# A relative-position bias read straight from a repeated table, a weight load moved later, and spare products in the waits at both ends of a four-layer attention kernel

## The chip, the cores and the metric

The kernel runs on one core of one Trainium2 chip. The metric is the device time of one execution in microseconds (us). A core has a matrix engine (TensorE, PE in the rows; PEld is its weight load), a vector engine (VectorE, DVE), a scalar engine (ScalarE, ACT), a general engine (GpSimd, POOL) and a sequencer that issues transfers (SyncE, SP). They run side by side and wait for each other on semaphores. TensorE writes to PSUM, the other data lie in SBUF.

## The reference

Sixteen items of 128 tokens by 256 features go through four layers. Layer 2 is the one whose bias is changed:

```python
x = _L0_xattn_ref(x, ctx, ctx, ...)       # 16 heads, one key/value head, window mask, gate, RMS norm
x = _L1_xattn_ref(x, ctx, idx, ...)       # each token looks at 3 neighbouring context rows (a gather)
x = _L2_xattn_ref(x, ctx, ...)            # self attention, then cross attention, 16 heads of 64
x = _L3_xattn_ref(x, ctx, mask, ...)      # a state-space block, then cross attention

# layer 2, both attentions
sim = jnp.einsum('bhnd,bhmd->bhnm', q, k)
sim = (sim + rel_pos_bias(rel_emb, n, m)) * SCALE     # bias[h, i, j] depends on j - i and the head alone
attn = jax.nn.softmax(sim, axis=-1)
out = jnp.einsum('bhnm,bhmd->bhnd', attn, v)
```

## The kernel before

Each item is 128 tokens on the 128 partitions, and each layer is a list of short stages (`kv0`, `l0_s0`, ..., `out1` for layers 0 and 1, `sa_...` and `ca_...` for layer 2, `m_...`, `kv3` to `c3_out` for layer 3). Four items are in work at a time, each in another layer. In the steady loop an order of the stages per engine (`ORDER`) is run for eleven turns. Ahead of the loop stands a filling (`HEAD`) and behind it a draining (`TAIL`). In both, a string per engine says which item-and-layer does its next stage. In the filling, `o` is item 0 in layers 0 and 1, `b` item 1 and `e` item 2 in the same layers, `a` item 0 in the self attention of layer 2, `c` item 0 in the cross attention. In the draining, `e`, `h` and `j` are the last three items in layer 3, `f` and `i` two of them in the cross attention. Every engine goes through its own string strictly in order, so a stage that waits holds all that stands behind it on that engine.

The bias of layer 2 is prepared once, in the filling. One product (L591) makes a row of 255 values for each of 32 heads (16 of each attention), VectorE scales it (L1155) and SP stores it to device memory (`bias_rows`, L523). SP waits for that and reads it back so that partition p holds the row shifted by p (L525): that is the bias with its rows in reverse order. Eight products with a reversed identity (stages `bias0` to `bias7`, L601, 512 columns each) turn it over into PSUM, and eight copies of VectorE (L1160) move it to `bias`. These sixteen stages are put between the stages of items 0 and 1. SP then loads the three weights of the self attention (L494), and only after them stores the keys and values of layer 1 for item 0 (`store_kv`, L471). GpSimd gathers three neighbouring rows per token from that store (L1528), and behind the gather, in its order, makes the norm of item 0 (`rms0`, L1501 and L1502), which `center0` needs.

A late group of nine weight loads follows when the context of item 0 is normalised. `c:ca_k`, the first keys of the cross attention, waits for the whole group. The output weights of the self attention are used by `a:sa_out`, which stands behind `c:ca_k` in TensorE's order.

`SPARE` names stages ahead of which TensorE does spare products whose result nobody reads: before, only for the last item in layer 3 (L916, 128 x 256, two instructions each). A product of 128 x 256 in this type is two instructions in the rows, as is one of 128 x 512.

Of the kernel before, what the change touches and what calls it, by code (L numbers as in the profile page):

```python
# [7 lines left out]
B, T, D = 16, 128, 256  # L8
# [29 lines left out]

_SETUP = [("buckets", 2 * T - 1), ("flip", P)]

# [41 lines left out]
def bias_constants():  # L82

    d = np.arange(2 * T - 1) - (T - 1)
    n = np.abs(d)
    far = 8 + sum((n * n >= 64 * 2 ** k).astype(int) for k in range(1, 8))
    bucket = 16 * (d >= 0) + np.where(n < 8, n, far)
    c = np.zeros((P, SETUP_W), np.float32)  # L90
    c[:BUCKETS, SETUP_AT["buckets"][0]:SETUP_AT["buckets"][1]] = np.arange(BUCKETS)[:, None] == bucket[None, :]
    c[:, SETUP_AT["flip"][0]:SETUP_AT["flip"][1]] = np.eye(P)[::-1]
    return c
# [16 lines left out]

FLIPS = 2 * 2 * HU * T // BANK
OPENING = PART1[:2] + ["bias_rows", "fold1"] + PART1[2:]
for _g, _stage in enumerate(("attn0", "gate0", "back0", "center0", "turn1", "near_q", "near_k", "turn_o1")):
    OPENING.insert(OPENING.index(_stage) + 1, f"bias{_g}")

# [11 lines left out]
HEAD = {  # L127
    "PE": "obooobobooboooobobobobooooboooobooobeeabbeabaaebaebeaecdeddadacdaedacecdcdeccdecececdecegigfihfgifghgihgifighfgifiihfffihgifgffhgihiihfhifif",
    "Activation": "oooboobobobobobbobobaeebaaebeedaecadadeacaddccededcceccdcefgfgifghgfiifhigfighgifihigfighhfhihfif",
    "DVE": "oobooboobobbboooooooooobooooobooeaeabebbeaebbbeabddadaaddedacdeccecceceeeedecihifhgifiifhgffigfggfgffifhffifhhffihiifiiigihf",  # L130
    "Pool": "oooboobobbaaebedadceeexdgfhifhffiiiih",
# [10 lines left out]
SPARE = {  # L142
    "drainingj": {"m_xbc": 2, "m_seg": 9, "m_xh": 1, "m_heads": 4, "hat3": 2, "q3": 1, "c3_p": 9, "c3_m": 1},
}


def merged(order, own, parts):
# [12 lines left out]

    "const_in", "w0_first", "w0_in", "w1_in", "wsa_in", "late_in",

    "prep_exp", "prep_done", "bias_ps", "bias_sb", "skewed_in",

# [23 lines left out]
def build(nc, tokT, ctx, idx, pad, cols, rows, consts, setup, rel, w0_q, w0_k, w0_v, w0_o, w0_g, w1_q, w1_kv, w1_o,  # L188
          wsa_q, wsa_kv, wsa_o, wca_q, wca_kv, wca_o, wm_in, wm_out, w3_q, w3_k, w3_v, w3_o, bias_rows, kv_rows, kv_rows2, out):
    with ExitStack() as stack:  # L190
# [110 lines left out]

        GW = 2 * 2 * HU * T
        skewed = A4[:, 0:GW]
        rows_at = A4[0:2 * H2, GW:GW + 2 * T - 1]
        set_at = A4[:, GW + 2 * T:GW + 2 * T + SETUP_W]
        rel_at = A4[0:BUCKETS, GW + 2 * T + SETUP_W:GW + 2 * T + SETUP_W + 2 * H2]

# [58 lines left out]
        CONSTS_IN = 6 * 16  # L366
        LATE_IN = 9 * 16

# [84 lines left out]
        def _(sp):  # L453
# [65 lines left out]
            for m in work1:  # L519
                for a in (0, EDGE + T):  # L520
                    sp.dma_start(m.kv_rows.ap()[a:a + EDGE], Q2["sa"][0:EDGE, 0:2 * D]).then_inc(sem["kv_out"], 16)
            sp.wait_ge(sem["bias_sb"], 1)
            sp.dma_start(bias_rows.ap(), rows_at).then_inc(sem["skewed_in"], 16)  # L523
            sp.wait_ge(sem["skewed_in"], 16)
            sp.dma_start(skewed.rearrange("p (h k) -> p h k", k=T),  # L525
                         bass.AP(tensor=bias_rows, offset=0, ap=[[1, P], [2 * T - 1, 2 * H2], [1, T]])).then_inc(
                             sem["skewed_in"], 16)
            weights("wsa_in", zip(W2["sa"], (wsa_q, wsa_kv, wsa_o)))
            store_kv(1)
# [9 lines left out]
            sp.wait_ge(sem["ctx_in"], 2 * 16)  # L539
            load_ctx(2)  # L540
            weights("late_in", zip(W2["ca"], (wca_q, wca_kv, wca_o)))
            weights("late_in", [(Wmi, wm_in), (Wmo, wm_out)])
# [17 lines left out]
        def _(pe):  # L560
# [27 lines left out]
            def bias_table(t):  # L588
# [3 lines left out]
                          stop=True).then_inc(sem["bias_ps"], 1)  # L592

            def bias_part(g):
                def run(t):
                    if g == 0:
                        pe.wait_ge(sem["skewed_in"], 2 * 16)
                    if g >= 2:
                        pe.wait_ge(sem["bias_sb"], g)
                    a = SETUP_AT["flip"]  # L600
                    pe.matmul((Pc, Pd)[g % 2], set_at[:, a[0]:a[1]], skewed[:, g * BANK:(g + 1) * BANK], start=True,  # L601
                              stop=True).then_inc(sem["bias_ps"], 1)
                return run


# [94 lines left out]
            def layer2(L):  # L700
# [19 lines left out]
                def queries(t):  # L720
                    S = set_of(t, L)
                    X = X2[S]
                    if L == "sa":
                        pe.wait_ge(sem["wsa_in"], 3 * 16)
# [61 lines left out]
                def project(t):  # L786
                    S = set_of(t, L)
                    X = X2[S]
                    need_unit(t, f"{L}_oT_sb", 1)
                    nk = M2 // P  # L790
                    product(X[:, 0:D], split(PA2[S], nk), rows_of(Wo, 0, D)).then_inc(sem[f"{L}_y"], 1)
# [103 lines left out]
            def project3(t):  # L895
# [4 lines left out]
            stages = {  # L900
                "bias_rows": [bias_table], **{f"bias{g}": [bias_part(g)] for g in range(FLIPS)},
                "kv0": [project0],
# [10 lines left out]
            def spare(where, name):  # L913

                for _ in range(SPARE.get(where, {}).get(name, 0)):
                    pe.matmul(Pa[:, 0:D], ident, cst[:, 0:D], start=True, stop=True)  # L916

# [191 lines left out]
        def _(dve):  # L1109
# [23 lines left out]
            for name in ("x2", "xa", "x4"):  # L1133
                dve.sem_inc(sem[name], 1)
            dve.memset(neg_half[:], -0.5)
            dve.memset(neg_one[:], -1.0)
# [19 lines left out]

            def bias_part(g):
                def run(t):
                    dve.wait_ge(sem["bias_ps"], g + 2)
                    dve.tensor_copy(bias[:, g // 4, g % 4 // 2, g % 2 * BANK:(g % 2 + 1) * BANK],  # L1160
                                    (Pc, Pd)[g % 2]).then_inc(sem["bias_sb"], 1)
                return run

            def held():
# [275 lines left out]
            def result3(t):  # L1440
# [5 lines left out]
            stages = {  # L1446
                "bias_rows": [bias_table], **{f"bias{g}": [bias_part(g)] for g in range(FLIPS)},
                "inputs": [inputs], "kv0": [project0],
# [236 lines left out]
```

## Time and profile before

| | |
|---|---|
| median of 3 runs | 1284.09 us |
| the three runs | 1284.09, 1281.96, 1287.12 us |
| span of the profiled execution, first to last instruction | 1284.9 us |
| TensorE busy | 1225.8 us, 95% of the span |
| VectorE, ScalarE, GpSimd busy | 883.1, 770.2, 332.6 us |
| chain that ended last | 89% of the span on TensorE |
| mean granted clock of TensorE | 0.985 of full |

The page has no time for the profiled execution but its span, so the sums are made against 1284.9 us; that lies 0.8 us above the median of the runs. The granted clock is the share of full speed (2.4 GHz) that TensorE was given; 0.50 is 1.2 GHz. The chain that ended last is read from the last instruction backwards, at each step to what released it.

### The profile page before, as it was taken

To read this page: it belongs to the slowest core of one execution; us is meant where nothing else is said; L and a number is where in the kernel's file an instruction comes from. 1 tells how busy PE (TensorE), PEld (TensorE's weight loads), DVE (VectorE), ACT (ScalarE), POOL (GpSimd) and SP (SyncE) were. 2 spreads that over 40 slices of the span, in tenths; PEclk is the share of its full clock that TensorE was granted. 3 is DMA by queue.
4 is the path that set the end of the run, shared out by engine and by line. 5 is a ranking of instruction groups with operands and counts; after the bars stand their busy time and mean duration, and the time that the engine had idled before them with its cause. 6 is when DMAs were issued, how large, how long until landed. Compare 5 with 4: busy or idle time off the path is not lost.

```text
span 1284.9 us, 27988 instructions
## 1 busy us (share of the span) xinstructions
PE 1225.8 (95%) x9644; PEld 988.3 (77%) x9644; DVE 883.1 (69%) x3414; ACT 770.2 (60%) x2658; POOL 332.6 (26%) x750
## 2 busy tenths in 40 slices
PE   5899899999999999999999999999999999999887
PEld 3568687788788787788788788878878787788665
DVE  4674667687686768678686867768676876836464
ACT  3447457565766756576775757576575655655533
POOL 2111441312314141222314131231414123112150
PEclk9899899999999999999999999999999999999899
DMA  7730001001010100001010100101010010000000
GB/s 219 290 120 13 34 2 43 13 11 44 0 49 4 49 4 25 28 8 45 0 49 4 44 9 8 45 0 49 4 49 4 16 37 34 5 6 1 9 1 13
DMA packets 28620, 44.67 MB, mean 35 GB/s; under 512 B 4716, under 2 KB 20620, under 8 KB 28056
## 3 DMA queue, kind: packets, MB, share of 16 engines
q1 hardware_dynamic: 26264, 31.42, 7.4%
q0 software_dynamic: 2304, 12.58, 2.7%
q8 instruction: 29, 0.48, 0.1%
q14 instruction: 23, 0.19, 0.0%
HBM read 37.64 MB, written 6.35 MB: 34 GB/s over the span
## 4 chain that ended last, share of the span: by engine, by line
PE 89%; DVE 5%; ACT 2%; issue 1%; DMA 1%; POOL 1%; SPq 0%; DVEq 0%; POOLq 0%
PE psum L574 57%; PE psum L568 11%; PE psum L759 5%; PE psum L782 4%; PE psum L625 3%; PE psum L821 2%; PE psum L876 1%; PE psum L836 1%; PE psum L647 1%; PE psum L916 1%; PE psum L677 1%; ACT A L938 1%; PE psum L891 1%; DVE A L1175 1%; ACT A L930 0%
## 5 line engine op out<-in xcount | busy, mean ns | idle before, releaser
L938 ACT ACTIVATE A<-A,small_ 128x128 f32<-128x128 f32 x640 | 248.5, 396 | 49.6 <-DVE small_ L1175 49.6
L930 ACT ACTIVATE A<-psum 128x512 f32<-128x512 f32 (+2 forms) x231 | 155.7, 700 | 173.7 <-PE psum L568 152.9
L568 PE MATMUL psum<-cst,A 128*128 128x128 f32 x888 | 131.5, 281 | 20.8 <-DVE A L1287 6.9
L568 PEld LDWEIGHTS psum<-cst,A 128*128 128x128 f32 x888 | 101.9, 143 | 43.8 <-issue 14.5
L938 ACT ACTIVATION_READ_ACCUMULATOR A<-A,small_ 128x1 f32 x640 | 125.0, 195 | 0.0
L1501 POOL TENSOR_SCALAR small_<-small_ 128x1 f32<-128x1 f32 x96 | 22.6, 236 | 370.1 <-DVE small_ L1189 203.7
L1175 DVE CUSTOM_DVE_ANT_0 A<-psum,cst 128x128 f32<-128x128 f32 x256 | 56.7, 287 | 66.6 <-PE psum L625 66.4
L1175 DVE CUSTOM_DVE_ANT_0 A<-psum,bias 128x128 f32<-128x128 f32 x264 | 58.4, 287 | 63.3 <-PE psum L759 63.3
L1185 DVE TENSOR_TENSOR A<-A,small_ 128x1024 f32<-128x1024 f32 x80 | 98.3, 1229 | 2.7
L938 ACT ACTIVATE sa_p<-sa_p,small_ 128x128 f32<-128x128 f32 x248 | 96.1, 398 | 4.3 <-DVE small_ L1175 4.3
L1366 DVE SCALAR_TENSOR_TENSOR A<-psum,half_cw,A 128x127 f32<-128x127 f32 (+2 forms) x270 | 70.7, 344 | 32.0 <-ACT A L1062 32.0
L1615 POOL TENSOR_TENSOR small_<-small_,neg_half 128x1 f32<-128x1 f32 x16 | 9.0, 565 | 316.8 <-DVE small_ L1408 316.8
L574 PEld LDWEIGHTS psum<-A,Wmi 128*128 128x128 f32 x600 | 69.3, 192 | 9.2 <-issue 9.1
L1175 DVE DVE_READ_ACCUMULATOR2_ANT small_<- 128x1 f32 x896 | 74.8, 83 | 0.1
L574 PE MATMUL psum<-A,Wmi 128*128 128x128 f32 x600 | 74.4, 279 | 0.0
L1502 POOL TENSOR_TENSOR small_<-small_,neg_half 128x1 f32<-128x1 f32 x96 | 59.2, 617 | 8.0
L946 ACT ACTIVATE A<-psum,col 128x128 f32<-128x128 f32 x94 | 38.0, 462 | 36.8 <-PE psum L568 36.7
L574 PE MATMUL psum<-A,Wcaq 128*128 128x128 f32 x480 | 56.3, 275 | 0.0
L574 PE MATMUL psum<-Wcao,A 128*128 128x256 f32 x240 | 56.2, 388 | 0.0
L574 PE MATMUL psum<-A,Wcakv 128*128 128x128 f32 x480 | 56.2, 275 | 0.0
L574 PEld LDWEIGHTS psum<-A,Wcaq 128*128 128x128 f32 x480 | 54.9, 192 | 0.5 <-ACT A L946 0.5
L574 PEld LDWEIGHTS psum<-A,Wcakv 128*128 128x128 f32 x480 | 54.8, 192 | 0.1
(314 smaller groups left out, 2886.8 us busy)
## 6 DMA issues: line engine op xcount, KB each, us to landing
kv_rows<-A SPq DMA_DIRECT2D x16, 256.0 KB
IN<-in_tokT SPq DMA_DIRECT2D x15, 256.0 KB, 2.6
A<-bias_rows SPq DMA_DIRECT2D x1, 2048.0 KB, 10.0
Wsakv<-in_wsa_kv SPq DMA_DIRECT2D x1, 2048.0 KB, 11.6
Wcakv<-in_wca_kv SPq DMA_DIRECT2D x1, 2048.0 KB, 12.8
ctx_end<-in_tokT SPq DMA_DIRECT2D x16, 128.0 KB, 2.2
out<-x_out SPq DMA_DIRECT2D x16, 128.0 KB, 1.7
IN<-in_ctx SPq DMA_DIRECT2D x15, 128.0 KB, 2.0
```

The source lines that it names most:

```text
L568: mm = pe.transpose(out[:, c * P:(c + 1) * P], src[:, c * P:(c + 1) * P], ident)
L574: mm = pe.matmul(out, lhs[k], rhs[k], start=(k == 0), stop=(k == len(lhs) - 1))
L625: mm = pe.matmul((m.Pa, m.Pb)[r], m.q0o[rows, w * T:(w + 1) * T], m.bk0[rows, :], start=True, stop=True)
L759: mm = pe.matmul(X[:, at:at + T], Q2[S][64 * e:64 * e + 64, a:a + T], K2[S][64 * e:64 * e + 64, a:a + T], start=True, stop=True)
L782: mm = pe.matmul(X[64 * e:64 * e + 64, at:at + T], V2[S][:, h * HD2:(h + 1) * HD2], (Q2, K2)[w][S][:, (4 * e + c) * T:(4 * e + c + 1) * T] ...
L930: return act.activation(out, in_, ACT.Copy)
L938: ins = act.activation(p[:, h * T:(h + 1) * T], p[:, h * T:(h + 1) * T], ACT.Exp, scale=-1.0, bias=sm(part, "nm", w * HU + h, w * HU + h + 1),
L946: ins = act.activation(out[:, k * T:(k + 1) * T], src[:, k * T:(k + 1) * T], ACT.Identity, bias=pc(shift, k), scale=pc(scale, k))
L1175: ins = dve.tensor_tensor_reduce(p[:, at], scores[:, at], extra(h), 1.0, TOP, ALU.add, ALU.min, sm(part_of(t, L), "nm", w * HU + h, w * HU ...
L1185: dve.tensor_tensor(heads(p), heads(p), each(rc, T), ALU.mult).then_inc(sem[f"{L}_probs"], 1)
L1366: ins = dve.scalar_tensor_tensor(to, m.P_4[:, c * T:(c + 1) * T - d], half_cw[:, c * TAPS + TAPS - 1 - d:c * TAPS + TAPS - d], to, ALU.mul ...
L1502: pool.tensor_tensor(out, t, neg_half[:, 0:1], ALU.pow).then_inc(sem[name], 1)
```

## The change

The reversed identity, the eight products and the eight copies go. `bias_rows` in device memory becomes sixteen copies of each head's row, written by one transfer whose source is repeated. Eight transfers of 16 partitions each read the bias in its right order into `bias`. VectorE waits for them ahead of item 0's first self-attention scores. The output weights of the self attention move to the head of the late group, and `a:sa_out` waits for that group. Spare products are put ahead of seven stages of the filling (on zeros, set by a VectorE memset at the start, into a PSUM bank that is not yet in use) and rearranged in the draining.

```diff
-_SETUP = [("buckets", 2 * T - 1), ("flip", P)]
+_SETUP = [("buckets", 2 * T - 1)]
...
-for _g, _stage in enumerate(("attn0", "gate0", "back0", "center0", "turn1", "near_q", "near_k", "turn_o1")):
-    OPENING.insert(OPENING.index(_stage) + 1, f"bias{_g}")
...
 SPARE = {
-    "drainingj": {"m_xbc": 2, "m_seg": 9, "m_xh": 1, "m_heads": 4, "hat3": 2, "q3": 1, "c3_p": 9, "c3_m": 1},
+    "fillingo": {"kv0": 8, "l0_s1": 4, "l0_p0": 4, "center0": 5, "turn_o1": 8},
+    "fillingb": {"kv0": 12, "l0_m1": 1},
+    "draininge": {"hat3": 1, "q3": 1, "c3_s": 1, "c3_p": 1},
+    "drainingj": {"m_dtz": 1, "m_seg": 9, "m_heads": 6, "kv3": 2, "c3_s": 2, "c3_p": 2},
+    "drainingh": {"m_seg": 9, "m_xh": 2, "q3": 1, "c3_p": 7},
 }
...
-        LATE_IN = 9 * 16
+        LATE_IN = 10 * 16
...
-            sp.dma_start(bias_rows.ap(), rows_at).then_inc(sem["skewed_in"], 16)
-            sp.wait_ge(sem["skewed_in"], 16)
-            sp.dma_start(skewed.rearrange("p (h k) -> p h k", k=T),
-                         bass.AP(tensor=bias_rows, offset=0, ap=[[1, P], [2 * T - 1, 2 * H2], [1, T]])).then_inc(
-                             sem["skewed_in"], 16)
-            weights("wsa_in", zip(W2["sa"], (wsa_q, wsa_kv, wsa_o)))
+            sp.dma_start(bias_rows.ap(), rows_at.unsqueeze(1).to_broadcast([2 * H2, WRAP, 2 * T - 1])).then_inc(sem["bias_in"], 16)
+            sp.wait_ge(sem["bias_in"], 16)
+            flat = bias[:].rearrange("p a w n -> p (a w) n").rearrange("p a (h k) -> p (a h) k", k=T)
+            for a in range(0, P, WRAP):
+                sp.dma_start(flat[a:a + WRAP], bass.AP(tensor=bias_rows, offset=T - 1 - a,
+                                                       ap=[[2 * T - 2, WRAP], [WRAP * (2 * T - 1), 2 * H2], [1, T]])).then_inc(
+                                                           sem["bias_in"], 16)
+            weights("wsa_in", [(W2["sa"][0], wsa_q), (W2["sa"][1], wsa_kv)])
...
+            weights("late_in", [(W2["sa"][2], wsa_o)])
             weights("late_in", zip(W2["ca"], (wca_q, wca_kv, wca_o)))
...
+                    if L == "sa":
+                        pe.wait_ge(sem["late_in"], LATE_IN)
...
+                n = SPARE.get(where, {}).get(name, 0)
+                if where == "fillingo" and name == "kv0":
+                    pe.wait_ge(sem["blank"], 1)
+                for _ in range(n):
+                    if where[:7] == "filling":
+                        pe.matmul(X2["sa"][:, 0:D], V2["sa"][:, 0:P], V2["sa"][:, 0:D], start=True, stop=True)
+                    else:
+                        pe.matmul(Pa[:, 0:D], ident, cst[:, 0:D], start=True, stop=True)
...
+            dve.memset(V2["sa"][:, 0:D], 0.0).then_inc(sem["blank"], 1)
...
+                if L == "sa" and w == 0 and t.first:
+                    dve.wait_ge(sem["bias_in"], 16 + P // WRAP * 16)
...
-    bias_rows = nc.dram_tensor("bias_rows", (2 * H2, 2 * T - 1), F32)
+    bias_rows = nc.dram_tensor("bias_rows", (2 * H2, WRAP, 2 * T - 1), F32)
```

`WRAP` is 16. With the sixteen stages gone from `OPENING`, their letters leave the strings of TensorE and VectorE; all other stages keep their order.

## Rows read from the trace of the kernel before

**Rows 1.** The page, part 2: busy tenths and granted clock in 40 slices.

```profile
PE   5899899999999999999999999999999999999887
PEclk9899899999999999999999999999999999999899
```

**Rows 2.** A stretch of the filling, TensorE: busy, granted clock, DMA share, GB/s.

```profile
64.00:66.00 2.00, 2.00 (x5) 0.50 1.07 370
```

**Rows 3.** The chain that ended last, filling: start us, us, what.

```profile
14.86 3.75 PE psum L574 x16
...
23.64 2.10 PE psum L625 x4
...
42.19 0.86 PE psum L601 x2
...
51.36 0.43 PE psum L677 x2
...
57.03 0.96 DVE A L1272
...
60.23 0.69 DVE bias L1160
...
65.16 1.72 PE psum L574 x4
```

**Rows 4.** Timeline of the filling; in brackets the engine's wait before, and its releaser.

```profile
14.86 1.19 PE L574 MATMUL psum<-A,W0k 128*128 128x128 f32 x4 [4.48 <-DMA A<-in_tokT]
...
23.64 2.08 PE L625 MATMUL psum<-A,IN 64*128 64x512 f32 x4 [2.04 <-DVE small_ L1175]
...
45.38 1.23 POOL L1528 DMA_INDIRECT A<-kv_rows,near_at  x1 [18.60 <-DMA kv_rows<-A]
...
62.76 0.69 PE L568 MATMUL psum<-cst,A 128*128 128x128 f32 x2 [3.73 <-DVE A L1287]
```

**Rows 5.** Transfers: KB each, median us from issue to landing.

```profile
IN<-in_tokT SPq DMA_DIRECT2D x15, 256.0 KB, 2.6
A<-bias_rows SPq DMA_DIRECT2D x1, 2048.0 KB, 10.0
...
W1kv<-in_w_kv SPq DMA_DIRECT2D x1, 512.0 KB, 5.0
...
bias_rows<-A SPq DMA_DIRECT2D x1, 31.9 KB, 1.5
```

**Rows 6.** The chain that ended last, draining.

```profile
1199.95 1.90 PE psum L568 x8
...
1232.58 3.59 PE psum L821 x4
...
1242.11 1.72 PE psum L821 x4
...
1271.05 5.27 PE psum L916 x18
1276.32 0.87 PE psum L568 x8
```

**Rows 7.** Timeline of the draining, TensorE.

```profile
1195.28 2.08 PE L574 MATMUL psum<-A,W3q 128*128 128x128 f32 x8 [0.90 <-ACT A L946]
...
1256.34 1.13 PE L574 MATMUL psum<-ctx_end,W3k 128*128 128x128 f32 x8 [0.33 <-issue]
...
1269.66 1.39 PE L568 MATMUL psum<-cst,A 128*128 128x128 f32 x8 [3.41 <-DVE A L1185]
```

**Rows 8.** Timeline of the draining, GpSimd and VectorE.

```profile
1239.03 1.90 POOL L1610 TENSOR_TENSOR sa_p<-cst,small_ 128x1024 f32<-128x1024 f32 x1 [0.21 <-POOLq L1485]
...
1239.18 2.82 DVE L1387 TENSOR_TENSOR A<-A 128x1024 f32<-128x1024 f32 x1
...
1270.89 1.23 DVE L1185 TENSOR_TENSOR sa_p<-sa_p,small_ 128x1024 f32<-128x1024 f32 x1
```

**Rows 9.** A stretch of the draining, TensorE: busy, granted clock.

```profile
1273.00:1274.00 1.00, 1.00 (x4) 0.64 0.00 0
```

More of the change, by code:

```diff
@@ L91, in bias_constants @@
     c[:BUCKETS, SETUP_AT["buckets"][0]:SETUP_AT["buckets"][1]] = np.arange(BUCKETS)[:, None] == bucket[None, :]
-    c[:, SETUP_AT["flip"][0]:SETUP_AT["flip"][1]] = np.eye(P)[::-1]
     return c
@@ L109 @@
 PARTS = {1: PART1, 2: PART2, 3: PART3, 4: PART4}
-FLIPS = 2 * 2 * HU * T // BANK
+WRAP = 16
 OPENING = PART1[:2] + ["bias_rows", "fold1"] + PART1[2:]
-for _g, _stage in enumerate(("attn0", "gate0", "back0", "center0", "turn1", "near_q", "near_k", "turn_o1")):
-    OPENING.insert(OPENING.index(_stage) + 1, f"bias{_g}")
 ORDER = {
@@ L127 @@
 HEAD = {
-    "PE": "obooobobooboooobobobobooooboooobooobeeabbeabaaebaebeaecdeddadacdaedacecdcdeccdecececdecegigfihfgifghgihgifighfgifiihfffihgifgffhgihiihfhifif",
+    "PE": "oboooboboobooobobbobooboboobeeabbeabaaebaebeaecdeddadacdaedacecdcdeccdecececdecegigfihfgifghgihgifighfgifiihfffihgifgffhgihiihfhifif",
     "Activation": "oooboobobobobobbobobaeebaaebeedaecadadeacaddccededcceccdcefgfgifghgfiifhigfighgifihigfighhfhihfif",
-    "DVE": "oobooboobobbboooooooooobooooobooeaeabebbeaebbbeabddadaaddedacdeccecceceeeedecihifhgifiifhgffigfggfgffifhffifhhffihiifiiigihf",
+    "DVE": "oobooboobobbboooooboooboeaeabebbeaebbbeabddadaaddedacdeccecceceeeedecihifhgifiifhgffigfggfgffifhffifhhffihiifiiigihf",
     "Pool": "oooboobobbaaebedadceeexdgfhifhffiiiih",
@@ L159 @@
 NAMES = [
-    "const_in", "w0_first", "w0_in", "w1_in", "wsa_in", "late_in",
-    "prep_exp", "prep_done", "bias_ps", "bias_sb", "skewed_in",
+    "blank", "const_in", "w0_first", "w0_in", "w1_in", "wsa_in", "late_in",
+    "prep_exp", "prep_done", "bias_ps", "bias_sb", "bias_in",
     "kv0", "q0", "l0_o", "attnT", "gateT", "out0", "x1c", "x1T", "kv1", "q1", "o1T", "y1",
@@ L300, in build @@
         pad_at = xc[:, 0:T].bitcast(I32)
[L302 to L306, printed above, removed]
+        rows_at = A4[0:2 * H2, 0:2 * T - 1]
+        set_at = A4[:, 2 * T:2 * T + SETUP_W]
+        rel_at = A4[0:BUCKETS, 2 * T + SETUP_W:2 * T + SETUP_W + 2 * H2]
         def C(name, p=P):
@@ L592, in bias_table @@
                           stop=True).then_inc(sem["bias_ps"], 1)
[L594 to L603, printed above, removed]
             def project0(t):
@@ L723, in queries @@
                     if L == "sa":
-                        pe.wait_ge(sem["wsa_in"], 3 * 16)
+                        pe.wait_ge(sem["wsa_in"], 2 * 16)
                     need(t, f"{L}_xnT")
@@ L900, in _ @@
             stages = {
-                "bias_rows": [bias_table], **{f"bias{g}": [bias_part(g)] for g in range(FLIPS)},
+                "bias_rows": [bias_table],
                 "kv0": [project0],
@@ L913, in spare @@
             def spare(where, name):
-                for _ in range(SPARE.get(where, {}).get(name, 0)):
-                    pe.matmul(Pa[:, 0:D], ident, cst[:, 0:D], start=True, stop=True)
+                n = SPARE.get(where, {}).get(name, 0)
[6 more added lines that the diff above has]
+                        pe.matmul(Pa[:, 0:D], ident, cst[:, 0:D], start=True, stop=True)
             in_turn(pe, "PE", stages, lambda: None, spare)
@@ L1155, in bias_table @@
                 dve.tensor_scalar(rows_at, Pd[0:2 * H2, 0:2 * T - 1], -HD2 ** -0.5, None, ALU.mult).then_inc(sem["bias_sb"], 1)
[L1157 to L1162, printed above, removed]
             def held():
@@ L1446, in _ @@
             stages = {
-                "bias_rows": [bias_table], **{f"bias{g}": [bias_part(g)] for g in range(FLIPS)},
+                "bias_rows": [bias_table],
                 "inputs": [inputs], "kv0": [project0],
```

## The prediction

> **What bounds the kernel now.** I read the page's slices first. TensorE is busy nine tenths or more of every slice but the first two, the fifth and the last three [rows 1]. The reader is to see that the middle is filled with matrix work, which this change leaves alone: whatever it can give or take lies in the first 76 us and the last 100 us. The slices also show that the granted clock is a little under full in many places, which hides how deep it falls in a few: a closer cut of the filling shows 0.50 with TensorE busy all the time [rows 2]. Next comes the chain that ended last, in order of time, for both ends: there each step is on the path, so a row's duration can be taken off it [rows 3, 6]. Then the timelines, for the waits: how long TensorE stood before a product and who let it go [rows 4, 7, 8]. The transfers come last [rows 5].
>
> One thing has to be seen before any sum. The same eight transposes take 1.90 us on the chain at 1199.95 and 0.87 at 1276.32 [rows 6], so a product at half clock costs about twice one at full. Before the first change of clock the page shows 1.00, but the four-piece product of l0_s1 at 23.64 takes 2.10 us [rows 3], the half-clock price; I take the opening to be at half clock.
>
> **Price of a spare.** It has the shape of `center0`'s product, 0.43 us on the chain [rows 3], 0.86 at half. Nine of them (18 instructions) took 5.27 us where the clock was partly half [rows 6]; the stretch 1273 to 1274 has 0.64 when TensorE had done nothing but eight transposes and spares [rows 9] since 1269.66 [rows 7]. So unbroken spares bring the clock back, there in about 4 us.
>
> **Opening, spares before kv0, l0_s1, l0_p0.** On the chain four groups of products, from 14.86 (3.75 us) to 23.64 (2.10), sum to 8.86 us with 0.98 and 2.03 between [rows 3]. At full clock they are half: -4.4. Before it, 20 spares and item 0's kv0 (3.75 at half, 1.9 at full) have to fit ahead of 14.86, when item 1's tokens land after a wait of 4.48 [rows 4]. With 4 us at half clock (4.7 spares) and the rest full (15.3 x 0.43 = 6.6, and 1.9) they need 12.5 us; started at some 1.4 us, when VectorE has set the zeros (an estimate), they fit with about 1 us over. If the clock never rose they would need 20 x 0.86 + 3.75 = 21 us and make item 1 some 7 us late. The four spares before l0_s1 take 1.7 of a wait of 2.04 [rows 4]; those before l0_p0 stand in a like wait. Value -4.4, bounds -4.6 and +7.
>
> **The flips go, up to center0.** `bias0` is 0.86 us on the chain at 42.19 [rows 3]: -0.86. A transpose of eight between runs at half clock and may or may not be helped: 0 to -1.0; I take -0.8. `bias2` (another 0.86) stood between kv1 and center0 and five spares (2.15) take its place: +1.29. That is center0 at 51.36 - 4.4 - 0.86 - 0.8 + 1.29 = 46.6, or -4.8.
>
> **What else center0 waits for.** The norm that it needs stands behind the gather in GpSimd's order, and the gather waited 18.60 us for the stored keys and values, until 45.38 [rows 4]. That store stands in SP's queue behind table, bias and weights. After the change the queue starts 2.4 us earlier (the table's product follows two of the groups above), the table is 510 KB instead of 31.9: 5.0 us for 512 KB instead of 1.5 [rows 5], and 1 MB of output weights is gone, 2.8 us at 370 GB/s [rows 2]. If the bias takes 10.0 us as before, the gather starts at 45.4 - 2.4 + 3.5 - 2.8 = 43.7; with 1.2 us for itself and about 1.4 for the norm on two engines, center0 could start at 46.3. So the spares end just later, and every microsecond that the bias takes beyond 10.3 delays center0 by one.
>
> **The read of the bias** is the unknown. Row for row it is the old one: 2 MB in pieces of 512 bytes, 10.0 us [rows 5]. But it is now eight transfers of 256 KB, each into 16 partitions. If they don't overlap, each costs the 2.6 us of a 256 KB load [rows 5], 20.8 in all. No row shows a large transfer into few partitions. I take 10.0, the row with the same bytes and pieces in flight together; the bounds are 8 and 20.8. The Trainium skill's page SBUF — State Buffer, section Door 1: The DMA port swizzle (why [64,N] ≈ [32,N]), speaks against this: partitions 0 to 15 reach only 4 of 16 ports, 104 GB/s measured. By it the 2 MB take an estimated 20 us, and the head's gain goes (a rival below); by the row it stays. No row here shows it.
>
> **center0 to turn_o1.** Three flips (`bias3` to `bias5`) stand between center0 and VectorE's neighbour product at 57.03, 2.6 us, of which 0.5 only covered waits for VectorE: -2.1. The copy of `bias6` sat in that chain, 0.69 [rows 3]: -0.6. Together -2.7, bounds -2.1 and -3.3.
>
> **turn_o1 to item 2.** TensorE waited 3.73 us [rows 4] and the clock was at half behind that wait [rows 2]. Eight spares fill 3.4 of that. Then out1's product takes 0.86 instead of 1.72 [rows 3] and the last flip (1.7 at half) goes. VectorE's gate work for item 1 is in between and takes about 1.1 back, and item 2's kv0 gains some 0.9 that was still at half. -2.6, bounds -1.7 and -3.7. Behind this TensorE has no gap (slices 3 and 4 [rows 1]), so the shift is carried on.
>
> Head: -4.8 - 2.7 - 2.6 = -10.1; with the gather so near behind the spares I count -9.5.
>
> **Costed at nothing.** The late output weights: `c:ca_k` already waits for the whole late group and stands ahead of `a:sa_out`, so the new wait there is met; the group has 1 MB more, 2.8 us, and starts earlier by more. VectorE's wait for the bias: all its work stands behind it, but it stands ahead of scores that follow three projections of layer 2 on TensorE, and the bias lands by 44 us even at 20.8. If that cover were gone the price would be the lateness. A setup load with 64 KB less: 0 to -0.2.
>
> **Draining, item e.** Three groups from 1195.28 (2.08, after a wait of 0.90 [rows 7]) to 1199.95 (1.90 [rows 6]) ran at half clock, 6.1 us together. Four single spares go into waits of that size. If the clock holds: -3.0, less 0.3 for ScalarE, which then comes last: -2.7. Bounds 0 and -3.2.
>
> **Item h, m_seg.** Nine spares ahead keep the clock: 1.72 as for item j at 1242.11 instead of 3.59 [rows 6], -1.87 on TensorE. But VectorE has item j's taps in front of what follows, and its product at 1239.18 took 2.82 because it stood against GpSimd's at 1239.03 [rows 8]: whichever goes first, j's m_seg waits for GpSimd. I take -0.1, bounds 0 and -1.1.
>
> **Item j.** Two spares before kv3 (0.87) meet a wait of 0.33 [rows 7]: +0.5. Two that stood before hat3 go: -0.6. Before c3_p, nine spares (5.27) become two, and seven move into the wait of 3.41 before item h's c3_p [rows 7]. The probabilities of j were ready at 1270.89 + 1.23 = 1272.1 [rows 8], its transposes began at 1276.32 [rows 6]: -4.2. The surest term.
>
> Tail: -2.7 - 0.1 + 0.5 - 0.6 - 4.2 = -7.1. **Sum:** 1284.9 - 9.5 - 7.1 = 1268.3 of the profiled execution; 0.8 less against the median of the runs gives 1267.5, and I say 1268.
>
> **Rivals.** (1) *The bias read goes 16 partitions at a time.* At 20.8 us instead of 10.3 center0 is 10.5 later, the head gives +1, the tail is kept: 1284.1 + 1 - 7.1 = 1278. For it: each transfer reaches few partitions, which is what the page cited above would slow; against it: eight are in flight, and the old read shared the queue with weights as well. It decides from 10.3 us on. (2) *Spares on zeros don't raise the clock*, the other side. The only spares in the trace are on the identity and constants [rows 6]. Then the opening costs +7 for kv0, +1.4 and +1.6 for the next two stages, center0 +3 and turn_o1 +3 (8 x 0.86 against 3.73), less 5.3 for the flips: +10.7, with the tail kept 1288; with the tail's clock gains lost too (its seven spares are then 6.0 us against 3.41), 1293. It decides from the point where the clock is still at half 6 us after the first spare. (3) *The tail's single spares don't hold the clock:* -2.7 is lost, 1271.
>
> **Chances.** The forecast with (3) inside 0.68, the slow read 0.22, spares without effect 0.05, some wait I don't see that eats the head 0.05 (1277). The range 1263 to 1279 takes in the best bounds (-11 and -9.5) and the slow read; the likeliest case's own is 1263 to 1273. A change of under 0.5% (6.4 us) can't be told from none here: 1277.7 is the line. Slow reads fall about half way beside it: faster 0.76, same 0.19, slower 0.05.
>
> **What would show it.** Granted clock and halved durations from the first products on; item 1's kv0 still at 14.9; center0 near 46.6 with spares right before it (the gather's start, 43.7 forecast, tells the slow read); no fall of the clock before turn_o1; item 0's turn_o1 near 55.3 instead of 62.76 [rows 4]; item j's c3_p starting 2.5 us behind item h's, not 6.7. Wrong if the gather starts after 45, or if TensorE's products in the opening still take 2 us for four pieces.

## The result, and the profile after

The changed kernel took 1278.76 us (median of 6 runs, 1278.47 to 1281.28) against 1284.05 for the kernel before: a ratio of 0.9959, 95% interval 0.9945 to 0.9974. It is 5.3 us faster. The interval bears that out, though it is less than the 0.5% that the prediction took as the least that can be told. The forecast was 1268; the measured time lies in the last microsecond of the range, which went to 1279 to take in a slow read. The profiled execution has a span of 1279.5 us, against 1284.9; it took 1281.28 us, 2.5 more than the median.

The page's slices, part 2, TensorE and its granted clock, to be read against [rows 1]:

```profile
PE   7789799999999999999999999999999999999997
PEclk9899999999999999999999999999999999999999
```

Two of the last three slices are fuller. In the filling the first is fuller (spares), and the second, third and fifth are emptier. The timeline of the opening on TensorE, against [rows 4]:

```profile
1.47 5.42 PE L912 MATMUL psum<-sa_v 128*128 128x256 f32 x16 [1.47 <-DVE sa_v L1133]
...
7.53 1.14 PE L576 MATMUL psum<-IN,W0q 128*128 128x128 f32 x8
...
15.59 0.68 PE L576 MATMUL psum<-A,W0k 128*128 128x128 f32 x4 [1.74 <-DMA A<-in_tokT]
...
22.63 1.13 PE L615 MATMUL psum<-A 64*128 64x512 f32 x4 [0.24 <-DVE A L1209]
```

Spares on zeros raise the clock: already item 0's first products run at full, and the four-piece products take 1.13 us where they took 2.08. Then SP's queue (start, time that the issue took):

```profile
18.63 0.68 SPq L522 DMA_DIRECT2D bias_rows<-A  x1
23.66 7.92 SPq L526 DMA_DIRECT2D bias<-bias_rows  x8
...
33.64 2.48 SPq L493 DMA_DIRECT2D Wsakv<-in_wsa_kv  x1
38.86 0.34 SPq L470 DMA_DIRECT2D kv_rows<-A  x1
```

The transfers of the same stretch (KB each, median us from issue to landing), against [rows 5], and behind them the stretch in which the bias is read (its bounds and length; busy us and instructions of PE, PEld, DVE, ACT, POOL; granted clock, DMA share, GB/s):

```profile
bias<-bias_rows SPq DMA_DIRECT2D x8, 256.0 KB, 10.4
Wsakv<-in_wsa_kv SPq DMA_DIRECT2D x1, 2048.0 KB, 17.0
...
bias_rows<-A SPq DMA_DIRECT2D x1, 510.0 KB, 5.0
```

```profile
24.00:40.00 16.00, 12.69 (x101) 8.56 (x100) 10.74 (x47) 13.01 (x54) 3.54 (x7) 0.89 1.18 132
```

The reader is to see 132 GB/s for 16 us with the DMA engines busy all the time (share 1.18). At that rate the 2 MB take 15.9 us. From the first issue to the last landing the read takes longer still. The last of its eight transfers by itself (its issue; issue to landing):

```profile
L526 SPq DMA_DIRECT2D bias<-bias_rows x1: 1965/1965/1965, 29.6 to 29.6; - x1
DMA to landing us min/median/max: 13.1/13.1/13.1
```

It lands at 42.7, so the read takes 19.0 us, where the old one took 10.0 from issue to landing [rows 5]. Three MB of weights stand behind it (the last lands at 50.7, 33.64 and 17.0 more), and item 0's keys and values behind those. What waits for that, on GpSimd and then on TensorE:

```profile
52.30 1.23 POOL L1522 DMA_INDIRECT A<-kv_rows,near_at  x1 [24.53 <-DMA kv_rows<-A]
```

```profile
46.19 2.32 PE L912 MATMUL psum<-sa_v 128*128 128x256 f32 x10
55.03 1.22 PE L667 MATMUL psum<-A,cst 128*128 128x256 f32 x2 [6.52 <-DVE A L1244]
...
57.25 1.91 PE L576 MATMUL psum<-A,W0o 128*128 128x128 f32 x8
...
66.06 0.44 PE L570 MATMUL psum<-cst,A 128*128 128x128 f32 x2 [0.54 <-DVE A L1281]
...
76.44 5.47 PE L576 MATMUL psum<-sa_p,Wsaq 128*128 128x128 f32 x32
```

`center0` starts at 55.03 (forecast 46.6) behind an idle 6.52 us, and what follows runs at half clock: 1.91 us for eight products that take 1.06 at full. The draining, against [rows 6, 7]:

```profile
1196.66 1.16 PE L576 MATMUL psum<-A,W3q 128*128 128x128 f32 x8 [0.46 <-ACT A L944]
...
1199.71 1.09 PE L570 MATMUL psum<-cst,sa_p 128*128 128x128 f32 x8 [0.23 <-DVE sa_p L1179]
...
1268.21 1.09 PE L570 MATMUL psum<-cst,A 128*128 128x128 f32 x8 [0.19 <-DVE A L1179]
...
1270.71 1.09 PE L570 MATMUL psum<-cst,sa_p 128*128 128x128 f32 x8 [0.54 <-DVE sa_p L1179]
```

Item e's groups hold the full clock, and item j's transposes begin 2.5 us behind item h's instead of 6.7.

Where the time went, by the starts of the same products in four traces (us; the last two kernels are experiments below):

| | before | after | spread reads | spares alone |
|---|---|---|---|---|
| gather on GpSimd | 45.38 | 52.30 | 45.08 | 42.45 |
| center0 | 51.36 | 55.03 | 48.05 | 46.27 |
| turn_o1, item 0 | 62.76 | 66.06 | 57.12 | 57.85 |
| l0_s0, item 2 | 70.93 | 71.53 | 62.59 | 63.92 |
| sa_q, item 0 (its own time) | 75.85 (3.84) | 76.44 (5.47) | 67.51 (3.84) | 68.83 (3.84) |
| last ca_q | 1179.80 | 1181.19 | 1169.80 | 1169.96 |
| span | 1284.9 | 1279.5 | 1268.1 | 1267.2 |

At the last ca_q the changed kernel is 1.4 us behind that of before, and 5.4 ahead at the end: the tail gave 6.8 and what lies before it took 1.4. Each column is one execution. By the runs' times that of the changed kernel lies 2.5 us above its kernel's median, that of spread reads 0.6 above and that of spares alone 2.8 below; that of before lies an estimated 2.6 above and not 0.8, for a time is 1.8 us more than the span in the changed kernel (1281.28 and 1279.5). So the last two rows carry doubts of that size.

### The profile page after: what moved, and what is told of

It is laid out like the page before. It is cut to its first block and busy times, and to the rows that moved or that the text cites. A ratio compares the mean times of both kernels' runs of the same rounds, so it can differ in the third digit from the quotient of the medians.

```text
span 1279.5 us, 28203 instructions
## 1 busy us (share of the span) xinstructions
PE 1233.0 (96%) x9744; PEld 998.6 (78%) x9744; DVE 879.0 (69%) x3407; ACT 768.1 (60%) x2658; POOL 332.3 (26%) x750
## 5 line engine op out<-in xcount | busy, mean ns | idle before, releaser
L1169 DVE CUSTOM_DVE_ANT_0 sa_p<-psum,bias 128x128 f32<-128x128 f32 x240 | 53.1, 287 | 2.8 <-PE psum L749 2.0
```

## Experiments

**1. The store ahead of the weights.** Ratio 0.9922 (0.9905 to 0.9940), 1272.78 us.

```
-weights("wsa_in", [(W2["sa"][0], wsa_q), (W2["sa"][1], wsa_kv)])
 store_kv(1)
+weights("wsa_in", [(W2["sa"][0], wsa_q), (W2["sa"][1], wsa_kv)])
```

> The changed kernel with one line moved: the store of item 0's keys and values is issued before the loads of layer 2's query and key/value weights, not behind them; the eight bias reads stay. Theory (the eight reads move about 130 GB/s and end near 40 us, and the loss of the head comes from the store, which stands behind reads and 3 MB of weights in SP's transfers): the read still ends near 40 us, the gather starts at 43 to 45 us instead of 52.3, center0 at 46 to 48 instead of 55.0, and the time is 1268 to 1272 us. Rival A (the store or the gather is late for a reason of its own, such as the gather's rows): the gather stays at 50 to 52.3 and the time at 1278. Rival B (the shift of center0 is taken back by a later wait, so that the queue costs nothing at the end): gather near 44, time still 1277 to 1279.

The gather came at 40.93 and center0 at 45.74, both earlier than expected; 2.1 us of that is the read's earlier start in this execution (21.59 against 23.66). The other 9.3 us show that the store's place in the queue is what held center0. But the median is 0.8 above the range. The profiled execution took 1269.60, 3.2 under the median, so it can't show all of that; one loss that it shows is VectorE's neighbour product:

```profile
51.37 0.96 DVE L1266 TENSOR_TENSOR A<-A 128x768 f32<-128x768 f32 x1 [1.80 <-DMA A<-kv_rows,near_at]
```

The gathered rows, issued at 40.93, were there only at 51.37: 3 MB of weights were moving beside them.

**2. One read into all partitions.** Ratio 1.0054 (1.0037 to 1.0071), 1291.04 us: slower than the kernel before.

```
-for a in range(0, P, WRAP):
-    sp.dma_start(flat[a:a + WRAP], bass.AP(tensor=bias_rows, offset=T - 1 - a,
-                 ap=[[2 * T - 2, WRAP], [WRAP * (2 * T - 1), 2 * H2], [1, T]]))
+sp.dma_start(flat, bass.AP(tensor=bias_rows, offset=0,
+             ap=[[1, P], [WRAP * (2 * T - 1), 2 * H2], [1, T]]))
...
```

> The changed kernel with the same repeated table, but read by one transfer into all 128 partitions instead of eight transfers into 16 each. The bias arrives in reversed order of the partitions, so layer 2's scores get another bias; everything else is as in the changed kernel. Theory (few partitions per transfer make the read slow): 2 MB land in about 10 us, at 34 us, the gather starts at 44 to 46 (the weights are still ahead of the store, but start 6 us earlier), the time is 1268 to 1272. Rival (the repeated table in device memory, 510 KB instead of 32, is slow to read from): the stretch moves about 130 GB/s again, the gather stays near 52 and the time near 1278.

Neither held. The stretch of the read, and center0:

```profile
24.00:46.00 22.00, 17.84 (x144) 12.12 (x143) 11.19 (x47) 14.92 (x55) 2.08 (x5) 0.92 0.75 84
```

```profile
65.69 1.22 PE L665 MATMUL psum<-A,cst 128*128 128x256 f32 x2 [18.29 <-DVE A L1242]
```

The one transfer moved 84 GB/s and took 31.5 us. So the way the source is read can be slow too, and this run alone tells nothing about the destination. Runs 3, 6 and 9 part the two.

**3. Reads of every eighth partition.** Ratio 0.9884 (0.9864 to 0.9905), 1269.24 us.

```
-for a in range(0, P, WRAP):
-    sp.dma_start(flat[a:a + WRAP], bass.AP(tensor=bias_rows, offset=T - 1 - a,
-                 ap=[[2 * T - 2, WRAP], [WRAP * (2 * T - 1), 2 * H2], [1, T]]))
+for a in range(P // WRAP):
+    sp.dma_start(flat[a::P // WRAP], bass.AP(tensor=bias_rows, offset=T - 1 - a,
+                 ap=[[2 * T - 1 - P // WRAP, WRAP], [WRAP * (2 * T - 1), 2 * H2], [1, T]]))
```

> The changed kernel with eight reads of 256 KB as before, each of 16 partitions, but of every eighth partition (0, 8, 16 ... and so on) instead of 16 neighbours; the bias is the right one. Theory (neighbouring partitions share the same few ways into the on-chip memory): the read takes 8 to 11 us, the gather starts at 44 to 46, time 1268 to 1272. Rival (eight queued transfers, their issue at about 1 us each on SP, or 512-byte pieces cost that time, wherever they land): 128 to 140 GB/s again, gather near 52, time near 1278.

The stretch of the read, and then TensorE:

```profile
26.00:34.00 8.00, 5.36 (x40) 4.10 (x39) 5.54 (x30) 5.64 (x22) 0.93 (x2) 0.80 1.24 217
```

```profile
30.87 3.54 PE L570 MATMUL psum<-cst,A 128*128 128x128 f32 x16 [2.11 <-ACT IN L928]
...
48.05 0.59 PE L667 MATMUL psum<-A,cst 128*128 128x256 f32 x2
...
49.43 1.06 PE L576 MATMUL psum<-A,W0o 128*128 128x128 f32 x8
```

The same table, number of transfers, bytes and pieces (and nearly the same step in the table from partition to partition, 988 bytes instead of 1016): 217 GB/s instead of 132, by which partitions a transfer fills. From the first issue to the last landing the read takes 13.2 us (23.04 to 36.2) instead of 19.0, above the 8 to 11 of the theory. The gather, at 45.08, is inside its range. center0 stands behind its spares without a wait, and the time is 9.5 us under the changed kernel's, 1.2 above the forecast.

**4. The tail's spares alone, on the kernel before.** Ratio 0.9945 (0.9926 to 0.9964), 1276.89 us.

```
 SPARE = {
-    "drainingj": {"m_xbc": 2, "m_seg": 9, "m_xh": 1, "m_heads": 4, "hat3": 2, "q3": 1, "c3_p": 9, "c3_m": 1},
+    "draininge": {"hat3": 1, "q3": 1, "c3_s": 1, "c3_p": 1},
+    "drainingj": {"m_dtz": 1, "m_seg": 9, "m_heads": 6, "kv3": 2, "c3_s": 2, "c3_p": 2},
+    "drainingh": {"m_seg": 9, "m_xh": 2, "q3": 1, "c3_p": 7},
```

> The kernel before with the draining's list of spare products alone taken from the change; bias, flips, loads and the filling are those of before. Theory (head and tail are separate, the tail is worth 6.8 us and the changed head nothing): 1277 to 1278 us, the same as the whole change, with item j's probability transposes 2.5 us behind item h's instead of 6.7. Rival (the tail's gain depends on where the head leaves the items, or part of the change's gain is in the head): 1280 to 1284.

The theory held: 6.6 us by the medians, and 2.5 us between the two transposes:

```profile
1264.95 1.09 PE L570 MATMUL psum<-cst,A 128*128 128x128 f32 x8 [0.19 <-DVE A L1187]
...
1267.45 1.09 PE L570 MATMUL psum<-cst,sa_p 128*128 128x128 f32 x8 [0.54 <-DVE sa_p L1187]
```

**5. Spread reads and the store ahead.** Ratio 0.9909 (0.9887 to 0.9931), 1273.73 us. Both diffs above together.

> The changed kernel with both earlier edits: reads of every eighth partition, and the store of item 0's keys and values ahead of the query and key/value weights. With the spread reads alone the gather started at 45.08 and center0 at 48.05, right behind its five spares, without a wait. Theory (once the read is quick, the spares and VectorE's neighbour work set the order, not the queue): gather at 41 to 42.5, center0 still at 46 to 48, time 1267 to 1271, no difference from the spread reads alone. Rival (the gather still sets the pace): each microsecond of the gather shows at the end, 1265 or less.

Gather and center0 (47.52) came where the theory put them, but the time is a miss on both sides: later than spread reads alone. VectorE, then TensorE, in an execution of 1276.48 us, 2.8 above the median:

```profile
52.66 0.96 DVE L1266 TENSOR_TENSOR A<-A 128x768 f32<-128x768 f32 x1 [1.31 <-DMA A<-kv_rows,near_at]
```

```profile
57.80 0.44 PE L570 MATMUL psum<-cst,A 128*128 128x128 f32 x2 [1.63 <-DVE A L1281]
58.71 2.08 PE L576 MATMUL psum<-W1o,A 128*128 128x256 f32 x4 [0.47 <-ACT A L928]
```

The gather was issued 3.9 us sooner (41.22 against 45.08), but into the weights' transfers, and its rows were late for VectorE. The lost wait is 1.63 us; what followed ran at half clock (2.08 us for four pieces), so l0_s0 of item 2 came 3.4 us later than with spread reads alone.

**6. The old small table, 16 neighbouring partitions.** One run, 1274.60 us.

```
-sp.dma_start(bias_rows.ap(), rows_at.unsqueeze(1).to_broadcast([2 * H2, WRAP, 2 * T - 1]))
+sp.dma_start(bias_rows.ap(), rows_at)
...
-    sp.dma_start(flat[a:a + WRAP], bass.AP(tensor=bias_rows, offset=T - 1 - a,
-                 ap=[[2 * T - 2, WRAP], [WRAP * (2 * T - 1), 2 * H2], [1, T]]))
+    sp.dma_start(flat[a:a + WRAP], bass.AP(tensor=bias_rows, offset=a,
+                 ap=[[1, WRAP], [2 * T - 1, 2 * H2], [1, T]]))
```

> The changed kernel with the old small table (31.9 KB, each row once) and eight reads of 16 neighbouring partitions from it. The bias arrives in reversed order of the partitions, so layer 2's scores get another bias. The old read took 2 MB from such a table into 128 partitions in 10.0 us, 210 GB/s. Theory (16 neighbouring partitions are slow to fill, whatever the source): 125 to 145 GB/s while the read runs alone, 14 to 16 us for it. Rival (the changed read is slow because of its source, the table of 510 KB): 200 to 215 GB/s, 10 us.

```profile
22.00:36.00 14.00, 10.58 (x74) 6.46 (x71) 9.38 (x53) 12.33 (x57) 4.51 (x7) 0.88 1.24 122
```

That stretch of the read shows 122 GB/s, a little under the theory's 125 and slower still than with the large table; from the first issue to the last landing it is 19.7 us (19.97 to 39.7). The large table is not what makes the changed read slow.

**7. Spread reads without the filling's spares.** Ratio 0.9938 (0.9917 to 0.9959), 1277.34 us.

```
-    "fillingo": {"kv0": 8, "l0_s1": 4, "l0_p0": 4, "center0": 5, "turn_o1": 8},
-    "fillingb": {"kv0": 12, "l0_m1": 1},
```

> The changed kernel with spread reads (1269.2 us) and without the filling's spare products; the draining's stay. Theory (the terms of the prediction: 4.4 us in the opening, some 2 to 3 behind turn_o1, less some 1 to 2 for the five spares ahead of center0): the products of the opening take twice as long again (four pieces 2.0 us instead of 1.1), center0 is 2 to 4 us later, sa_q of the second stage 4 to 8 us later, time 1273 to 1278. Rival (the gather and VectorE set the head's end, so that TensorE's clock there is worth little): 1269 to 1271.

As the theory said: the spares are worth 8.1 us by the medians, 6.9 by the two ratios. TensorE:

```profile
50.22 0.70 PE L665 MATMUL psum<-A,cst 128*128 128x256 f32 x2 [0.43 <-DVE A L1242]
...
59.40 0.69 PE L568 MATMUL psum<-cst,A 128*128 128x128 f32 x2 [3.88 <-DVE A L1279]
60.56 2.07 PE L574 MATMUL psum<-W1o,A 128*128 128x256 f32 x4 [0.47 <-ACT A L926]
```

center0 is only 2.2 us later, but the unfilled wait of 3.88 brings the half clock, and sa_q starts at 74.85 instead of 67.51. With the tail's spares and the new bias this kernel is where the tail alone was (0.9938 and 0.9945): the new way of the bias by itself, quick read included, gave nothing that can be told. It is 3.1 us ahead of the kernel before at l0_s0 of item 2 (67.79 against 70.93) and only 1.0 at sa_q, because the half clock lasts longer.

**8. Spread reads, the weights behind the next loads, four spares at the second transposes, two at center0.** Ratio 0.9872 (0.9850 to 0.9894), 1268.40 us.

```
-    "fillingo": {"kv0": 8, "l0_s1": 4, "l0_p0": 4, "center0": 5, "turn_o1": 8},
+    "fillingo": {"kv0": 8, "l0_s1": 4, "l0_p0": 4, "l0_p1": 4, "center0": 2, "turn_o1": 8},
...
-weights("wsa_in", [(W2["sa"][0], wsa_q), (W2["sa"][1], wsa_kv)])
 store_kv(1)
...
 load_tokens(2)
+weights("wsa_in", [(W2["sa"][0], wsa_q), (W2["sa"][1], wsa_kv)])
```

> A version meant to be quicker than both: spread reads, the store of item 0's keys and values ahead of layer 2's query and key/value weights, these weights issued only behind the next item's index and token loads, so that the gathered rows share the transfers with nothing large; four more spares ahead of the first item's second transposes of probabilities (1.7 of a wait of 2.11 us), and two instead of five ahead of center0. Theory (center0 is now held by its spares and VectorE's neighbour work by the gathered rows, which land near 51): center0 at 44 to 46, the neighbour work's first product at 48 to 50 instead of 51.98, time 1265 to 1268. Rival (VectorE or ScalarE takes it back ahead of item 0's second layer, as when center0 came 2.3 us earlier and turn_o1 0.6): 1268 to 1271. Third: the weights come too late for sa_q at 67.5, 1272 or more.

```profile
30.51 1.09 PE L570 MATMUL psum<-cst,A 128*128 128x128 f32 x8 [0.19 <-ACT IN L928]
...
45.52 0.59 PE L667 MATMUL psum<-A,cst 128*128 128x256 f32 x2
...
54.59 0.44 PE L570 MATMUL psum<-cst,A 128*128 128x128 f32 x2 [0.42 <-DVE A L1281]
```

Every stage came as the theory had it: the transposes at full clock, center0 at 45.52, VectorE's neighbour product at 49.45, turn_o1 2.5 us ahead of spread reads alone. The time did not: the median is 0.4 above the theory's range and in the rival's. The profiled execution has a span of 1263.9, but the five runs lie between 1265.74 and 1269.86, so the median can't be told from that of spread reads. Both beat the kernel before and the change.

**9. One read, partitions far apart in the table.** One run, 1268.97 us.

```
+sp.dma_start(flat, bass.AP(tensor=bias_rows, offset=0,
+             ap=[[30, P], [WRAP * (2 * T - 1), 2 * H2], [1, T]]))
...
```

The lines that go are those of run 2.

> The changed kernel with one read of the repeated table into all 128 partitions, as in the slow one-transfer run (70 to 110 GB/s), but each partition begins 120 bytes behind its neighbour in the table instead of 4, so that the 128 partitions read from 16 KB and not from the same 1 KB at a time. Layer 2 gets a wrong bias. Theory (that run was slow because all partitions read the same few addresses, with the 32 rows 16 KB apart): 190 to 215 GB/s and 10 us for 2 MB, gather at 43 to 47. Rival (rows 16 KB apart, or one transfer of the repeated table, are slow whatever the partitions read): below 120 GB/s again, gather past 55.

```profile
bias<-bias_rows SPq DMA_DIRECT2D x1, 2048.0 KB, 10.5
```

In the list of transfers the read takes 10.5 us instead of 31.5: one transfer of the same bytes from the same table into the same partitions. The gather came at 42.60, a little ahead of the theory. So run 2 was slow by what its 128 partitions read, 4 bytes apart, and not by the large table or the single transfer as such. That is a part of the cause and not all of it: the old read has its partitions 4 bytes apart too (last section). The time is near that of spread reads.

**10. The c3_p spares alone, on the kernel before.** Ratio 0.9971 (0.9957 to 0.9984), 1280.30 us.

```
-    "drainingj": {"m_xbc": 2, "m_seg": 9, "m_xh": 1, "m_heads": 4, "hat3": 2, "q3": 1, "c3_p": 9, "c3_m": 1},
+    "drainingj": {"m_xbc": 2, "m_seg": 9, "m_xh": 1, "m_heads": 4, "hat3": 2, "q3": 1, "c3_p": 2, "c3_m": 1},
+    "drainingh": {"c3_p": 7},
```

> The kernel before with one edit of the draining: two instead of nine spares ahead of item j's c3_p and seven ahead of item h's. The prediction put this at 4.2 us and the whole tail at 7.1 (6.6 with all of the tail's spares). Theory: item j's transposes begin 2.5 us behind item h's instead of 6.7, time 4 us under that of before, 1279 to 1281. Rival (the seven spares make item h's transposes later, or the gain needs the other spares ahead of it): under 2 us, 1282 to 1285.

3.1 us by the medians, below the 4.2 of the forecast and inside the range. In the trace item j's transposes begin 2.5 us behind item h's (1264.92 and 1262.42). Its nine runs lie between 1275.5 and 1283.3, so the difference from 4.2 is not settled.

**11. The output weights early again, with spread reads.** Ratio 0.9922 (0.9906 to 0.9937), 1274.05 us.

```
-weights("wsa_in", [(W2["sa"][0], wsa_q), (W2["sa"][1], wsa_kv)])
+weights("wsa_in", zip(W2["sa"], (wsa_q, wsa_kv, wsa_o)))
...
-weights("late_in", [(W2["sa"][2], wsa_o)])
...
```

> The changed kernel with spread reads (1269.2 us) and layer 2's first output weights loaded in their old place, ahead of the store of item 0's keys and values, instead of late. The prediction costed the late load at nothing for the weights' reader and counted 2.8 us for the store in front of which 1 MB less stands. Theory: the gather starts at 47.4 to 48 instead of 45.08, center0 1 to 2.5 us later than 48.05, time 1270 to 1273. Rival (five spares and VectorE's neighbour work hold the head there anyway): 1268 to 1270.

The gather came where the theory put it; the time is above its range. GpSimd, then TensorE:

```profile
47.88 1.23 POOL L1521 DMA_INDIRECT A<-kv_rows,near_at  x1 [21.04 <-DMA kv_rows<-A]
```

```profile
50.60 0.70 PE L666 MATMUL psum<-A,cst 128*128 128x256 f32 x2 [2.70 <-DVE A L1243]
...
52.30 1.92 PE L575 MATMUL psum<-A,W0o 128*128 128x128 f32 x8
...
71.57 5.47 PE L575 MATMUL psum<-sa_p,Wsaq 128*128 128x128 f32 x32
```

2.8 us more in the queue cost 4.8 at the end, by the medians: center0 is 2.55 us late, and behind the idle 2.70 ahead of it the eight products take 1.92 us, at half clock again. By sa_q it is 4.1 late (71.57 against 67.51); sa_q itself takes 1.6 longer, and why is open (see the end of the next section).

**12. The change's spares alone, with the bias as before.** Ratio 0.9899 (0.9881 to 0.9916), 1271.77 us.

```
 SPARE = {
-    "drainingj": {"m_xbc": 2, "m_seg": 9, "m_xh": 1, "m_heads": 4, "hat3": 2, "q3": 1, "c3_p": 9, "c3_m": 1},
+    "fillingo": {"kv0": 8, "l0_s1": 4, "l0_p0": 4, "turn_o1": 8},
+    "fillingb": {"kv0": 12, "l0_m1": 1},
...
+                        pe.matmul(X2["sa"][:, 0:D], V2["sa"][:, 0:P], V2["sa"][:, 0:D], start=True, stop=True)
...
+            dve.memset(V2["sa"][:, 0:D], 0.0).then_inc(sem["blank"], 1)
```

> The kernel before with all the spare products of the change, but for the five ahead of center0 (a product that turns the bias stands there); the bias, its small table, its flips on TensorE and the early output weights stay as before. Without the filling's spares the spread-read version took 1277.3 us and the kernel before with the tail's spares 1276.9, so the new way of the bias by itself was worth nothing that shows. Theory (the head's gain is the clock, and the flips cost little where they stand in waits): the opening's four-piece products take 1.1 us, center0 comes at 46 to 49, time 1269 to 1272. Rival (the flips stand in the way once the clock is full, or the store behind 3 MB of weights holds the gather at 44 to 45.4): 1272 to 1276. Third (nothing is gained in the head without the bias change): 1277.

The draining entries are those of run 4. The table of starts above has its trace, of an execution 2.8 us under the median: the opening at full clock, center0 at 46.27 (sooner than with spread reads, with three flips ahead of it), turn_o1 at 57.85. The kernel with none of the bias change (and so without the late output weights and the five spares ahead of center0) beats the one with all of it by 0.6% (0.9899 against 0.9959, intervals apart); the bias change as it was made took back more than half of what the spares gave.

## Why the prediction was wrong, and where it was right

**The step that failed is "The read of the bias".** It put the read at 10.0 us, from the row of one transfer into 128 partitions [rows 5], with 8 and 20.8 as bounds and a chance of 0.22 for the slow read; from the first issue to the last landing it measured 19.0. Run 6 shows the cause with the old source (122 GB/s into 16 neighbouring partitions), run 3 with the new one (217 when the 16 partitions lie eight apart, and 9.5 us of the time back). The page that the prediction weighed against the row, the Trainium skill's SBUF — State Buffer, section Door 1: The DMA port swizzle (why [64,N] ≈ [32,N]), pointed the right way: its 4 ports for partitions 0 to 15 mean 109 GB/s at its 27.2 a port. The 122 and 132 that were measured lie a tenth to a fifth above that. For partitions eight apart its formula gives 8 ports and an estimated 218; 217 was measured. The runs show the rates and not the ports. The row was of another shape, and the rule bore on the shape.

**"What else center0 waits for"** had the right mechanism and a price too low. The sign that it named, a gather after 45, came: 52.30, 8.6 us later than the forecast's 43.7. The read is 9.0 of these, and the queue's late start 1.0 (it was issued at 23.66, not 22.7; item 1's tokens landed later, and the table behind them was written at 18.63, not 17.7). Back come 0.2 behind the read (the 3 MB of weights land 8.0 us after it, 8.2 by the forecast) and 1.2 from their landing to the gather (1.6, 2.8 before). "Every microsecond delays center0 by one" held for center0: 19.0 is 8.7 beyond 10.3, which gives 55.3, and 55.03 was measured. It did not hold for the end: behind the idle 6.52 us TensorE ran at half clock, so center0 to turn_o1 took 11.03 us (11.40 before, 9.07 with spread reads). Run 11 goes the same way: 2.8 late, 4.8 lost.

**Rival 1** is what happened. Its 20.8 for the read was near the 19.0. That its 1278 came so near is partly luck: center0 was 3.7 us later than before and not 5.7, and the half clock behind the wait, which it left out, took the difference back (center0 to turn_o1 gave 0.4 and not 2.7). **Rival 2** fell with the first products of the opening, **rival 3** with item e's groups (1.16 and 1.09 us).

**The head's other terms** show in the trace of spread reads, where the read is quick. center0 is 3.3 us earlier instead of 4.8. Of the missing 1.5, 0.8 is the transposes at 30.87 (run 3): the prediction took that much for their clock, and they stayed at half. With four spares ahead (run 8) eight of them take 1.09, but that doesn't show what the spares are worth there, for in run 12 they ran at full behind the same wait without them:

```profile
30.59 1.09 PE L572 MATMUL psum<-cst,A 128*128 128x128 f32 x8 [2.11 <-ACT IN L940]
```

center0 to turn_o1 is 2.3 shorter (forecast 2.7), turn_o1 to item 2 2.7 (forecast 2.6, though its parts add up to 2.4). That is 8.3 at l0_s0 and at sa_q, and 10.0 at the last ca_q, against the 9.5 counted. In the 1100 us between, the granted clock falls in three short stretches before (0.57 from 137 to 141, from 154 to 158 and from 1072 to 1076) and in one with spread reads (0.66 from 146 to 151), with TensorE busy in all of them. That fits the last 1.7 in sign; no run was made on it.

**"Costed at nothing"** was half right. The late output weights cost their readers nothing (they land at 61.8, and the first product that reads them starts at 119.9), but moving them away from the store is worth 4.8 us (run 11), which the prediction counted only as 2.8 in a sum that it then thought hidden by the spares. **The flips** cost what the prediction said where it said so: with them center0 to turn_o1 takes 11.58 us (run 12), without them 9.07 (run 3). But without them the table is 510 KB and read in eight transfers, and the gather starts at 45.08 instead of 42.45; turn_o1 ends up 0.7 us apart (57.12 and 57.85), and the two times can't be told apart (0.9884 and 0.9899, their intervals overlap). What paid in the head was the spares and with them the clock: 8.1 us with spread reads (run 7), while the new way of the bias without them gave nothing that can be told.

**The tail** was right: 7.1 forecast, 6.8 in the trace, 6.6 alone (run 4). Its surest term, c3_p, has the 2.5 us spacing that was named; alone it gave 3.1 instead of 4.2 (run 10).

**Left open:** sa_q ran partly at half clock (5.47 us) in the changed kernel and in run 11, and at full (3.84) in those of before, spread reads and spares alone, behind like waits. The trace shows the clock at 0.65 and 0.50 from 76 to 80 with TensorE busy; no run was made on what lets it fall there. The length of a wait alone does not settle it. Behind the same wait of 2.11 us, in the same place, sixteen transposes took 3.4 to 3.6 us in the changed kernel and in runs 3, 5 and 11, most of it at half clock, while in runs 1, 2, 6, 9 and 12 the first eight took 1.09 us, at full.

## What to carry to other kernels

When a transfer is split, take its price from a row with the same partitions for each piece, not with the same bytes; 16 partitions spread over the memory filled 1.6 times as fast as 16 neighbours (217 against 132 GB/s), and one transfer into all 128 was done sooner than eight spread ones (10.5 against 13.2 us, runs 9 and 3). A small store at the end of a queue behind megabytes of weights is the thing to follow: see who waits for it, and what shares the transfers with the gather that it releases. Where an engine's clock falls in waits, an idle stretch costs itself and the half-speed work behind it, so spares in waits can be worth more than the work that a rewrite takes away; price the two apart.

## What the runs showed of the hardware

| 2 MB in 512-byte pieces: source | partitions of one transfer | GB/s in a stretch of the read | first issue to last landing |
|---|---|---|---|
| small table, partitions 4 bytes apart | 128 | 280 | 10.0 us (before) |
| small table, partitions 4 bytes apart | 16 neighbours | 122 | 19.7 us (run 6) |
| repeated table, partitions about 1 KB apart | 16 neighbours | 132 | 19.0 us (after) |
| the same | every eighth, 16 | 217 | 13.2 us (run 3) |
| repeated table, partitions 120 bytes apart | 128 | 263 | 10.5 us (run 9) |
| repeated table, partitions 4 bytes apart | 128 | 84 | 31.5 us (run 2) |

The stretches of before and run 9 are 24 to 30 and 24 to 32, the others are shown above. The 210 GB/s that the expectation of run 6 gives for the old read is 2 MB over 10.0 us, in which the first bytes have still to come and the last to land; so 280 is the rate to hold against 122. Even the quick reads, in pieces of 512 bytes, stay at 217 to 280 GB/s, half to two thirds of the 416 that the weights move from 42 to 44 in the changed kernel. The last line was not expected: the old read has its partitions 4 bytes apart as well and takes 10.0 us, but its rows lie 1 KB apart in the table and not 16. Neither alone makes a read slow here; together they do. What in the device memory does it, no run shows.
